# Turning the solved triangle with products by the identity on PE and copies on ACT, for seven of eight heads

### Which function is being tuned?

```python
def step(S, x):
    qt, kt, vt, bt, gt = x
    S = S * jnp.exp(gt)[..., None, None]
    kv = jnp.einsum('bhk,ebhkv->ebhv', kt, S)
    delta = (vt[None] - kv) * bt[..., None]
    S = S + kt[None, :, :, :, None] * delta[..., None, :]
    ot = jnp.einsum('bhk,ebhkv->ebhv', qt * scale, S)
    return (S, ot)
...
core = jnp.einsum('ble,eblhv->blhv', w_full, o)
gate = _silu((h @ Wg).reshape(Bs, Ls, H, DV))
core = core * jax.lax.rsqrt(jnp.mean(core * core, axis=-1, keepdims=True) + 1e-05)
core = core * o_norm_weight * gate
return core.reshape(Bs, Ls, VDIM) @ Wo
```

### Which lines change?

Turns 0 to 6 leave DVE. PE waits for the masked triangle and multiplies each 32x32 block, loaded as weights, by the identity: 31 steps times 4 row groups, 124 products of 32x32 by 32x32 in a turn, spread over four PSUM banks. ACT copies each bank (up to 32x8 columns) into the tile CT. Both queues get the turns at fixed places: turn 0 between the scores of pairs 1 and 2, turn 1 behind the scores of pair 3 and ahead of the norms of head 3 and core, and so on for each pair: an odd turn ahead of the first half of core, an even one behind the second half. Turn 7, at the end, stays on DVE.

```diff
--- before.py
+++ after.py
@@ -68,9 +68,10 @@
 def phases():
 
     yield from ((("values", 0), len(FIRST)), (("scores", 0), 24), (("decays", 0), 8), (("gates", 0), 8),
-                (("decays", 1), 8), (("scores", 1), 24), (("scores", 2), 24), (("decays", 2), 8), (("scores", 3), 24))
+                (("decays", 1), 8), (("scores", 1), 24), (("turn", 0), 4), (("scores", 2), 24), (("decays", 2), 8), (("scores", 3), 24))
     for c in range(1, NC):
-        yield from ((("core", c - 1, 0), 8), (("decays", 2 * c + 1), 8), (("core", c - 1, 1), 8))
+        yield from ((("turn", 2 * c - 1), 4), (("core", c - 1, 0), 8), (("decays", 2 * c + 1), 8), (("core", c - 1, 1), 8))
+        yield ("turn", 2 * c), 4
         if c + 1 < NC:
             yield ("decays", 2 * c + 2), 8
         yield from ((("project", c - 1), 8), (("values", c), 8), (("gates", c), 8))
@@ -567,9 +568,21 @@
                 for table, e in DECAYS:
                     mm(psum[:, bank(), :], LGT[:, e, :], late_(table), start=True, stop=True).then_inc(bank_filled, 1)
 
+            def turn(n):
+
+                pe.wait_ge(unfolded, n + 1)
+                for k in range(4):
+                    o = bank()
+                    for t in range(8 * k, min(8 * k + 8, T)):
+                        for j in range(4):
+                            p = slice(32 * j, 32 * j + 32)
+                            last = mm(psum[p, o, 32 * (t % 8):32 * (t % 8) + 32], ar(U0 + t, (32, TP))[p], late_("eye")[p, 32 * j:32 * j + 32],
+                                      start=True, stop=True, tile_position=(32 * j, 32 * j), skip_group_check=True)
+                    last.then_inc(bank_filled, 1)
+
             def core(c, r):
 
-                pe.wait_ge(ct_done, 2 * c + 2)
+                pe.wait_ge(bank_free, ends["turn", 2 * c + 1])
                 pe.wait_ge(bank_free, ends["values", c])
                 o = [bank() for j in range(4)]
                 for i in range(16):
@@ -587,7 +600,7 @@
             def last_core():
 
                 c = NC - 1
-                pe.wait_ge(ct_done, 2 * c + 2)
+                pe.wait_ge(ct_done, 1)
                 pe.wait_ge(bank_free, ends["gates", c])
                 pe.wait_ge(reduced, H)
                 pe.wait_ge(lgt_done, H)
@@ -630,13 +643,16 @@
             gates(0)
             decays(1)
             scores(1)
+            turn(0)
             scores(2)
             decays(2)
             scores(3)
             for c in range(1, NC):
+                turn(2 * c - 1)
                 core(c - 1, 0)
                 decays(2 * c + 1)
                 core(c - 1, 1)
+                turn(2 * c)
                 if c + 1 < NC:
                     decays(2 * c + 2)
                 project(c - 1)
@@ -819,6 +835,13 @@
                     o = filled()
                     f(ar((A0[n % 2] if table == "sumA" else EC0) + S * e, (1, S)), psum[:, o, :], ACT.Exp).then_inc(bank_free, 1)
 
+            def turn(n):
+
+                for k in range(4):
+                    o, a, z = filled(), 8 * k, min(8 * k + 8, T)
+                    f(CT[:, n % 2, :, a:z].rearrange("p b t -> p t b"), psum[:, o, 0:32 * (z - a)].rearrange("p (t b) -> p t b", b=TP),
+                      ACT.Copy).then_inc(bank_free, 1)
+
             def core(c, r):
 
                 log_and_exp()
@@ -1278,8 +1304,6 @@
                         tt(low, low, plow, ALU.subtract).then_inc(low_sub, 1)
                     if n and r == 29:
                         unfold(n - 1)
-                    if n and r == (27 if n % 2 == 0 else 13):
-                        turn(n - 1)
                     if n + 1 < H and r == (17 if n == 1 else 25):
                         take(n + 1)
                     if n + 1 < H and r == (14 if n == 1 else 21):
@@ -1299,7 +1323,7 @@
                 dve.wait_ge(sub3, 30 * (n + 1))
                 dve.wait_ge(reduced, n + 1)
                 if n:
-                    dve.wait_ge(ct_done, n)
+                    dve.wait_ge(bank_filled, ends["turn", n - 1])
                 tt(UD, ar(RF0 + 1, (32, 16), (1, T)), ar(C30 + 1, (32, 16), (1, T)), ALU.add)
                 tt(UO, ar(RF0, (32, 15), (1, 15)), ar(C30 + 991, (-33, 15), (1, 15)), ALU.add).then_inc(added, 1)
 
@@ -1312,8 +1336,7 @@
             def turn(n):
 
                 dve.wait_ge(unfolded, n + 1)
-                if n >= 2:
-                    dve.wait_ge(core_sq, 8 * (n // 2))
+                dve.wait_ge(core_sq, 8 * (n // 2))
                 nc.vector.transpose(CT[:, n % 2, :, 0:T].rearrange("p b t -> p t b"), ar(U0, (1, T), (32, TP))).then_inc(ct_done, 1)
 
             take(0)
```

### What does the profiler show before the change?

The page is one execution under the profiler, slowest core; times in us unless marked ns, Lnnn a source line. Parts: engine busy times, 40 slices in busy tenths (PEclk is TensorE's granted clock), DMA queues, the critical chain, the costliest instruction groups (busy, mean ns, idle before and its releaser), DMA issues.

```text
span 673.0 us, 14632 instructions
## 1 busy us (share of the span) xinstructions
PE 497.2 (74%) x5848; PEld 340.6 (51%) x5848; DVE 541.8 (81%) x1412; ACT 327.5 (49%) x572; POOL 395.8 (59%) x601
## 2 busy tenths in 40 slices
PE   4789696499577997799675499664099867079668
PEld 3676485376333665557432278332058524068428
DVE  6757548526389997399999998999999999999443
ACT  5134511697374754575564336665033666115460
POOL 1733001410058788318895988889988889998100
PEclk9788658598597978799576599687589977679788
DMA  9400000000620037331701000100100000000003
GB/s 196 162 0 1 1 0 1 0 1 3 113 78 0 2 63 191 56 72 66 128 1 63 1 0 1 65 1 1 63 1 0 2 1 2 0 1 0 3 2 121
DMA packets 41284, 24.72 MB, mean 37 GB/s; under 512 B 33664, under 2 KB 39168, under 8 KB 40192
## 3 DMA queue, kind: packets, MB, share of 16 engines
q1 hardware_dynamic: 41216, 23.78, 14.5%
HBM read 13.36 MB, written 10.42 MB: 35 GB/s over the span
## 4 chain that ended last, share of the span: by engine, by line
DVE 42%; PE 37%; ACT 8%; POOL 7%; issue 3%; DMA 2%; SPq 1%; DVEq 0%; POOLq 0%; ACTq 0%
DVE psum L1278 7%; DVE arena L1273 7%; PE psum L515 6%; PE psum L568 5%; DVE arena L1266 5%; DVE psum L1275 5%; PE psum L623 4%; PE psum L527 4%; PE psum L533 3%; PE psum L391 3%; POOL arena L951 2%; POOL arena L949 2%; PE psum L458 2%; DVE psum L1247 2%; PE psum L505 1%
## 5 line engine op out<-in xcount | busy, mean ns | idle before, releaser
L951 POOL TENSOR_TENSOR arena<-arena 128x30 f32<-128x30 f32 (+14 forms) x240 | 127.1, 530 | 18.8
L949 POOL TENSOR_TENSOR arena<-arena 128x30 f32<-128x30 f32 (+14 forms) x240 | 118.7, 494 | 18.3
L1278 DVE TENSOR_TENSOR psum<-psum,arena 128x336 f32<-128x336 f32 (+27 forms) x232 | 109.0, 470 | 0.0
L1273 DVE TENSOR_TENSOR arena<-psum,arena 128x336 f32<-128x336 f32 (+27 forms) x232 | 107.1, 461 | 0.0
L1275 DVE TENSOR_TENSOR psum<-psum,arena 128x162 f32<-128x162 f32 (+13 forms) x240 | 86.8, 362 | 0.3
L1266 DVE TENSOR_TENSOR arena<-psum,arena 128x162 f32<-128x162 f32 (+13 forms) x240 | 84.7, 353 | 1.7
L568 PE MATMUL psum<-keep,arena 128*128 128x512 f32 x128 | 72.7, 732 | 16.0 <-ACT arena L811 16.0
L934 POOL TENSOR_TENSOR arena<-arena 128x512 f32<-128x512 f32 x16 | 30.5, 1904 | 86.9 <-ACT arena L820 72.5
L515 PE MATMUL psum<-hnT,keep 128*128 128x512 f32 x128 | 62.9, 640 | 4.1 <-ACT s L776 4.1
L623 PEld LDWEIGHTS psum<-keep,gbuf 128*128 128x128 f32 x248 | 58.2, 310 | 14.9 <-DVE gbuf L1338 6.0
L623 PE MATMUL psum<-keep,gbuf 128*128 128x128 f32 x248 | 56.0, 377 | 5.1 <-DVE gbuf L1338 5.1
(11 more groups left out here) (217 smaller groups left out, 1026.2 us busy)
## 6 DMA issues: line engine op xcount, KB each, us to landing
scratch<-s SPq DMA_DIRECT2D x32, 256.0 KB, 5.3
arena<-scratch SPq DMA_DIRECT2D x7, 1024.0 KB, 4.8
keep<-in_late_dram SPq DMA_DIRECT2D x1, 2309.0 KB, 9.0
arena<-in_xT_dram SPq DMA_DIRECT2D x3, 672.0 KB
out_dram<-h SPq DMA_DIRECT2D x7, 256.0 KB, 2.0
arena<-in_early_dram SPq DMA_DIRECT2D x1, 880.0 KB, 5.0
arena<-in_xT_dram SPq DMA_DIRECT2D x1, 588.0 KB
out_dram<-h SPq DMA_DIRECT2D x1, 192.0 KB, 1.9
```

The lines of the kernel that those rows point to most:

```text
L949: tt(p, ar(C30 + 32 * r + r + 1, (0, r), (1, m)), ar(A30 + r + 1, (32, r), (0, m)), ALU.mult).then_inc(mul3, 1)
L951: tt(o, o, p, ALU.subtract).then_inc(sub3, 1)
L1273: tt(plow, column, ar(a0 + fold(0, r), (S, 3), (32, cut), (0, m)), ALU.mult).then_inc(low_mul, 1)
L1278: tt(low, low, plow, ALU.subtract).then_inc(low_sub, 1)
```

### How fast was the old version?

| | before |
|---|---|
| time, median of 3 | 671.26 us (670.49 to 680.43) |
| profiled execution, its own time | 675.2 us |
| its span | 673.0 us |
| granted clock of TensorE, mean | 0.798 |
| DVE busy | 541.8 us (81%) |
| PE busy | 497.2 us (74%) |
| POOL busy | 395.8 us (59%) |
| ACT busy | 327.5 us (49%) |

### What was predicted before the run?

DVE and POOL, equally full, were taken to bound each head. 671.3 - 1 (POOL's shrunken waits) + 6 (turn 1) + 1 (later odd turns) = 677 us; predicted 676.5 us, between 669 and 683.

### Did it help?

The edit cost 1.3% of the run time.

| | before | after |
|---|---|---|
| time, median of 20 runs each | 674.07 us (669.86 to 680.43) | 684.03 us (679.15 to 693.69) |
| ratio | | 1.0134, 95% interval 1.0102 to 1.0167 |
| profiled execution, its own time | 675.2 us | 679.15 us |
| its span | 673.0 us | 677.0 us |

The change makes the kernel about 9 us slower (1.34% of 671 us). The executions of one kernel spread over 10 us and more, and the profiled execution of the change is its fastest of 20, so the two spans differ by only 4.0 us. The profiles are therefore compared by stretches within each, also those of two experiments, with turns 0 and 1 on DVE and with 16 products in turn 1, which are of slow executions (span 683.3 us).

A forecast was written before the change was run, and what follows sets the result against it.

The forecast's parts named there:

- What bounds the kernel: End of every head: DVE and POOL meet, POOL as full; a faster DVE gives about 0.2 us a head, 1 us in all.
- Where the loss comes from: Turn 1, between the last scores and head 3's norms and core: no slack, so its length goes straight to the end.
- Its size: Turn 1 on PE and ACT: 5 to 7.5 us from a core half of about 8 us; 6 us taken.
- The later odd turns: Odd turns after turn 1: last some 4 us longer than on DVE, costing 0.5 us each at heads 5 and 7's gates.
- Turn 0: called free: Turn 0 on PE and ACT: falls where both wait for the scores' stores, so it costs nothing.
- The way to the other side: Strongest counter-case: turn 1's products issue in 3 us and heads shorten by 1 us each, ending at about 668 us.

### Why the prediction had the direction and missed the size

A turn is the transpose of one head's solved triangle, core multiplies the turned triangles of a pair of heads by the values, in two halves. ACT takes core's square roots (here "roots"), and POOL's gates wait for them.

**What bounds the kernel: right.** The prediction said that DVE and POOL meet at the end of every head, and that taking 14.1 us of transposes off DVE would give back only about 1 us, as POOL is as full. With the seven turns left out on every engine, the kernel was 3 us faster (0.4 to 5.7), and the three heads from head 4 on took 159.02 us in place of 159.20; 2.6 us came in the two heads before them.

**Where the loss comes from: right.** It named turn 1, which stands on PE and ACT between the last scores and the norms of head 3 and core, with POOL's gates waiting behind. That is the main cause of the measured 1.34%: with turn 1 alone put back on DVE, the ratio fell from 1.0134 to 0.9989 (0.994 to 1.0038), and POOL's wait ahead of its first gate from 10.95 to 2.70 us. With turn 1 as the only one on PE, that wait was 8.15 us and the ratio 1.0106 (0.9992 to 1.022).

**Its size: the step that failed.** The prediction took 6 us for turn 1. It had read about 8 us for a nearly equal group of products, core's second half, and brought that down to 5 to 7.5 us though the group was only 4 products smaller; and it had no term for what turn 1 does to the core behind it. Measured from the last scores to the norms of head 3, the stretch went from 1.3 to 9.2 us, so turn 1 takes 7.9 us of the chain: 4.2 us in which PE has records of its products, 4.3 us of gaps among them, and 0.6 us for the last copy, less 1.2 us that ran beside the last scores' copy. With 16 products in place of 124 the stretch was 3.05 us, so the products and their gaps, and not ACT's copies, are most of it. The gaps make the difference to a usual turn: the other six took 3.8 to 6.4 us with one gap at most, turn 1 took 8.5 us with two.

The core behind it became longer as well: from its first record to ACT's first square it took 9.1 us in place of 7.1, with 4.6 us of gaps in place of 2.7. The last scores came 0.7 us later, and 1.3 us came back between core's squares and its roots. Together the first half's roots came 9.2 us later (end at 349.16 us, before at 339.94), half as much again as the 6 us. The store of the last scores ran under this core in both kernels. Holding it back shrank the gaps in turn 1 and core from 8.9 to 5.7 us, in a kernel whose ratio of 1.0065 (0.999 to 1.014) does not tell whether the time came down with them.

The granted clock of TensorE is not what made turn 1 long: it was 0.50 there, the lower of its two levels (1.2 GHz), and 128 multiplications took 2.05 us; in the first 124 of turn 0 it was 1.00, and they took 2.02 us.

**What nothing in the sum foresaw: part of it is given back.** Core's second half followed the first sooner (roots 26.6 us apart in place of 30.6), so POOL's second wait fell from 6.37 to 2.60 us. That is why 10.0 us lost in one head became 6.6 us over two. Of those 4.0 us, 2.5 lie in the second half's own products: from the last copy of the decays to ACT's first square it took 5.5 us in place of 8.0, as PE stood still once in it, for 2.0 us, where it had stood still twice before, for 2.2 and 2.1 us, the second time two multiplications before the end. That this one fell away is luck of where the gaps fall, and nothing that a turn on PE earns.

**The later odd turns: over-priced.** The prediction added 0.5 us each for the gates of heads 5 and 7. Neither gate waited in the profile of the change, and with turns 2 to 6 on PE and 0 and 1 on DVE the ratio was 0.9998 (0.9955 to 1.0041). PE and ACT have that room in a pair of heads. Leaving out all seven turns gave 0.9955 (0.9915 to 0.9994), so the later ones may cost up to some 3 us, hidden behind what DVE gains.

**Turn 0: called free, and left open.** It was to disappear under the wait for the scores' stores. In the profile of the change ACT's first scores after it were released by PE, not by the store, and from the start of ACT's last copy of the scores of pair 1 to the norms of head 2 it took 40.6 us, before 36.7 us. Over the eight profiles (the two kernels and six variants of the change) the stretch lies between 35.2 and 39.9 us without turn 0 on PE and between 40.6 and 43.6 us with it. But DVE, which waits for those norms, was spared a transpose at the same place, and the times with and without it (0.9989 and 0.9998) do not tell it apart from nothing; the 2 us between the 6.6 us seen in heads 2 to 4 and the 9 us of the ratio may be turn 0 or the spread of single executions.

**The figure.** 676.5 us was forecast on a before of 671.26 us. The ratio would make that 680.3 us; the median of 684.03 us also holds the shift of before's own median to 674.07 us. The range ended at 683 us. The way to the other side, products issuing in 3 us and heads shorter by 1 us each, fell on both counts: 4.2 us plus 4.3 us of gaps, and three heads that together gained 0.8 us.

### What carries over to other kernels?

When two engines meet at the end of every round, price the relief of one by the other's wait for it: 0.3 to 1.0 us a head here, where 14.1 us taken off DVE gave back 3 us. Price the work that is moved by its place: with six turns on PE in places with room the kernel was as fast as before (0.9989, within 0.6%), and one between a finished product and the first consumer of the next stage cost about the whole 1.34%. Many small matmuls take the time of their records and of the gaps among them, so size them by a neighbour of as many instructions in the same traffic, gaps included, and do not scale it down. Expect such gaps to move when instructions are added ahead of them, for better or worse.

### What did the runs show of the hardware?

PE's small matmuls do not stream without end: in turn 1 and the core behind it the records come in runs of 128 multiplications (81 and 45 in the one with a wait in it), with as many weight loads, and between the runs are 1.0 to 3.6 us of idle time that nothing releases. Five other turns had one such gap, of 1.08 to 2.30 us, two of them although PE had just waited 2.4 and 2.5 us for DVE; one turn, behind 80 large products that took 14.3 us, ran its 248 multiplications in 3.75 us with none. The Trainium skill, "Runtime: NRT & Kernel Launch", section "Instruction fetch mechanics", says that an engine's instructions are refilled in blocks of 256, by a DMA queue that the sequencer drives, and that crossing a block is mostly hidden. The size agrees with the runs of 128 and 128 here, and with packets of 16 KB (0.98 MB in 60); "mostly hidden" does not hold for these groups, where the gaps were 8.9 us of some 18. That the gaps are waits for the fetch is inferred; what was shown is that two of them shrink from 2.78 and 3.60 us to 1.7 us when a store that kept the DMA engines busy is moved away. A store does not make a gap by itself: under the moved one a turn ran its 248 multiplications in 3.74 us with none.

DVE's add of two SBUF tiles took 0.68 us in the last head of the change, where POOL had nothing left to do, and 1.73 us at the end of head 3, where it started just behind POOL's product of two SBUF tiles:

```profile
418.69 1.27 POOL L960 TENSOR_TENSOR arena<-arena 128x512 f32<-128x512 f32 x1
```

That product, first by 0.07 us, took 1.27 us, and the same product beside DVE's next instructions took 2.72 us. The Trainium skill, "SBUF — State Buffer", says that a DVE operation with two SBUF inputs and a GpSimd one that reads SBUF take the shared port pair in turn, each for its whole length. The rows agree with that, though no run here took one of the two away. From head 3 on POOL idled 0.33 us for DVE in each head of the change, and not less, even where DVE had been waiting for POOL; that this is the same port is likely and not shown.
